# Taking the rows of a last quantized stage one by one on the previous stage's PSUM banks

### What is the reference?

```python
x = x + jnp.tanh(g_xattn[3]) * _L3_xattn_ref(_layernorm(x, axis=-1), ctx_2048, ctx_2048)
x = x + jnp.tanh(g_ffn[3]) * _L3_ffn_ref(_layernorm(x, axis=-1), L3_ffn_gate_w, ...)
...
def bit_linear(x, w, b):
    gamma_x = jnp.clip(jnp.max(jnp.abs(x), axis=-1, keepdims=True), 1e-05, None)
    scale_x = 127.0 / gamma_x
    x_dq = jnp.clip(jnp.round(x * scale_x), -128.0, 127.0) / scale_x
    ...
    return jnp.einsum('bsd,hd->bsh', x_ste, w_ste) + b
gate = jax.nn.silu(bit_linear(x, gate_w, gate_b))
val = bit_linear(x, val_w, val_b)
return bit_linear(gate * val, out_w, out_b)
```

### What does the change do?

Row 0's moments come in the causal attention's group 7, its centring before the last weighting of the attention, its rounding before row 1's add. The peak is taken of x minus its mean and multiplied by the reciprocal root afterwards. The last stage works on the causal attention's PSUM banks, and is called from that stage's own programs. GpSimd splits the inverse into its three parts, row by row; ScalarE copies the transposed parts from PSUM, as VectorE did before. The dummy matmuls of the two joints go from 16 + 76 and 20 to 10 and 8.

```diff
@@ causal attention, VectorE @@
             if n == HALF + 3:
                 added(0)
+                dve.wait_ge(stats_done, 1)
+                bit.norm.sums(nc, dve, [0])
+        bit.centred(dve, 0)
         weighed(1)
+        bit.rounded_input(dve, 0)
         added(1)
         dve.wait_ge(stats_done, NT)
+        bit.vector(dve)
@@ causal attention, the other engines @@
             block_queries(nc.gpsimd, n, qbd_ready)
+        bit.gpsimd(pool)
...
         factors_taken(1)
+        bit.scalar(act)
...
         result(NT - 1)
-
-        keep_busy(nc, g, ps_s[0][:, 0], 8)
+        bit.tensor(pe)
@@ last stage, VectorE @@
+    def centred(self, dve, r):
+        nc, step = self.nc, self.step
+        step(nc.vector.tensor_scalar(self.cen[:, r], self.g.x[:, r], self.norm.mean(r), None, ALU.subtract))
+        step.on(nc.vector.tensor_reduce(self.peak[:, r:r + 1], self.cen[:, r], AX.X, ALU.max, apply_absolute_value=True))
+
+    def rounded_input(self, dve, r):
+        ...
+        norm.rooted(dve, r)
+        dve.wait_ge(self.steps, step.n)
+        step(nc.vector.tensor_scalar(top, self.peak[:, r:r + 1], rstd, 1e-5, ALU.mult, ALU.max))
+        nc.vector.reciprocal(per, top).then_inc(self.per_ready, 1)
+        dve.wait_ge(self.per_ready, r + 1)
+        step(nc.vector.scalar_tensor_tensor(factor, per, 127.0, rstd, ALU.mult, ALU.mult))
+        nc.vector.tensor_scalar(self.rnd[:, r], self.cen[:, r], factor, MAGIC_ROUND, ALU.mult,
+                                ALU.add).then_inc(self.q_ready, 1)
+
+    def scales(self, dve, r):
+        ...
...
-        norm.on_vector(nc, dve)
-        inputs()
-        inverse_parts()
+        self.norm.sums(nc, dve, [1])
+        self.scales(dve, 0)
+        self.centred(dve, 1)
+        self.rounded_input(dve, 1)
+        self.scales(dve, 1)
         product(0, 0)
@@ last stage, ScalarE @@
+        queries(0)
+        inverses(0)
+        silu(0, 0)
+        queries(1)
+        silu(0, 1)
+        inverses(1)
+        silu(1, 0)
+        silu(1, 1)
@@ last stage, GpSimd @@
+            pool.wait_ge(self.per_ready, r + 1)
+            split(nc.gpsimd.tensor_scalar(inv, self.per[:, r:r + 1], 127.0, None, ALU.mult))
+            split(nc.gpsimd.tensor_copy(parts[:, 0], inv.to_broadcast([P, PARTS])))
+            split(nc.gpsimd.tensor_tensor(rest, inv, parts[:, 0, 0:1], ALU.subtract))
+            split(nc.gpsimd.tensor_copy(parts[:, 1], rest.to_broadcast([P, PARTS])))
+            split(nc.gpsimd.tensor_tensor(rest, rest, parts[:, 1, 0:1], ALU.subtract))
+            nc.gpsimd.tensor_copy(parts[:, 2], rest.to_broadcast([P, PARTS])).then_inc(self.parts_ready, 1)
...
+        self.norm.on_gpsimd(nc, pool, g, [0])
+        pool.wait_ge(self.bias_gated, 1)
+        with_bias(0)
+        inverse_parts(0)
+        self.norm.on_gpsimd(nc, pool, g, [1])
+        inverse_parts(1)
+        with_bias(1)
@@ last stage, TensorE @@
-        keep_busy(nc, g, ps_g[0][:, 0:C], 38)
+        queries(0)
+        keep_busy(nc, g, ps_g[0], 5)
         gate(0, 0)
         value(0, 0)
+        inverses(0)
         gate(0, 1)
...
+        queries(1)
+        inverses(1)
+        gate(1, 0)
...
-        keep_busy(nc, g, bank_q[:].rearrange("p j t -> p (j t)"), 10)
+        keep_busy(nc, g, self.bank_q, 4)
```

More of the change, by code:

```diff
@@ L127, in __init__, with sums @@
         self.summed = self.base
-    def on_vector(self, nc, dve, tiles=None, beside=()):
-        tiles = range(self.n) if tiles is None else tiles
+    def sums(self, nc, dve, tiles):
         for r in tiles:
@@ L138, in on_vector, with rooted @@
                                 ALU.mult).then_inc(self.var_ready, len(tiles))
+    def rooted(self, dve, r):
+        dve.wait_ge(self.rstd_ready, self.base + r + 1)
+    def on_vector(self, nc, dve, tiles=None, beside=()):
+        self.sums(nc, dve, range(self.n) if tiles is None else tiles)
         for work in beside:
@@ L1947, in causal_attention_phase @@
     free = banks_f[0][:, 0:P]
+    bit = Bit(nc, Phase(nc, ctx, g.stretch, "bit"), g,
+              [bank[:].rearrange("p g t -> p (g t)") for bank in ps_s + ps_p]
+              + [bank[:].rearrange("p h b q -> p (h b q)") for bank in ps_o] + [bank[:] for bank in banks_f])
     tri_ready = ph.sem("tri_ready")
@@ L1987, in _ @@
             block_queries(nc.gpsimd, n, qbd_ready)
+        bit.gpsimd(pool)
+    @block.sync
+    def _(sp):
+        bit.sync(sp)
     @block.vector
@@ L2155 @@
 PARTS = 3
+NP = PARTS * PARTS
 BIT_NAMES = ("bit_gate_w", "bit_val_w", "bit_out_w")
 MAGIC_ROUND = 1.5 * 2.0 ** 23
[L2160 to L2217, removed]
@@ new lines, with __init__ @@
+class Bit:
+    def __init__(self, nc, ph, g, banks):
+        self.nc, self.g = nc, g
+        self.norm = Norm(ph, g.norms, g.stats, EPS)
+        self.cen = ph.sb("cen", [P, NT, C])
+        self.rnd = ph.sb("rnd", [P, NT, C])
+        self.qxt = ph.sb("qxt", [P, NT, CH, P], BF16)
+        self.peak = ph.sb("peak", [P, NT])
+        self.top = ph.sb("top", [P, NT])
+        self.per = ph.sb("per", [P, NT])
+        self.factor = ph.sb("factor", [P, NT])
+        self.inv = ph.sb("inv", [P, NT])
+        self.scale = ph.sb("scale", [P, NT, 2])
+        self.inv_rest = ph.sb("inv_rest", [P, NT])
+        self.inv_parts = ph.sb("inv_parts", [P, NT, PARTS, PARTS], BF16)
+        self.inv_rows = ph.sb("inv_rows", [NP, NT, P], BF16)
+        self.least = ph.sb("least", [P, NT])
+        self.out_scale = ph.sb("out_scale", [P, NT])
+        self.act_g, self.hid = (g.swi_raw[:].rearrange("p t w -> p (t w)")[:, n * NT * HID:(n + 1) * NT * HID]
+                                .rearrange("p (r w) -> p r w", r=NT) for n in range(2))
+        self.peaks_h = ph.sb("peaks_h", [P, NT, 2])
+        self.half_size = ph.sb("half_size", [P, NT])
+        self.size_h = ph.sb("size_h", [P, NT])
+        self.inv_h = ph.sb("inv_h", [P, NT])
+        self.scale_h = ph.sb("scale_h", [P, NT])
+        self.qht = ph.sb("qht", [P, NT, HB, P], BF16)
+        self.gated_bias = ph.sb("gated_bias", [P, C])
+        self.base = ph.sb("base", [P, NT, C])
+        self.ps_g, self.ps_v = banks[0:2], banks[2:4]
+        self.ps_t = [bank.rearrange("p (j t) -> p j t", t=P) for bank in banks[4:6]]
+        self.ps_y, self.bank_q = banks[6:8]
+        self.ps_q = [bank[:, 0:C].rearrange("p (h t) -> p h t", h=CH) for bank in banks[6:8]]
+        self.ps_i = banks[4][0:NP].bitcast(BF16)[:, 0:NT * P].rearrange("p (r t) -> p r t", r=NT)
+        self.steps = ph.sem("steps")
+        self.per_ready = ph.sem("per_ready")
+        self.q_ready = ph.sem("q_ready")
+        self.qt_made = ph.sem("qt_made")
+        self.qt_ready = ph.sem("qt_ready")
+        self.scale_ready = ph.sem("scale_ready")
+        self.splitting = ph.sem("splitting")
+        self.parts_ready = ph.sem("parts_ready")
+        self.parts_made = ph.sem("parts_made")
+        self.inv_rows_ready = ph.sem("inv_rows_ready")
+        self.gate_made = ph.sem("gate_made")
+        self.val_made = ph.sem("val_made")
+        self.silu_ready = ph.sem("silu_ready")
+        self.hid_ready = ph.sem("hid_ready")
+        self.inv_h_ready = ph.sem("inv_h_ready")
+        self.h_ready = ph.sem("h_ready")
+        self.ht_made = ph.sem("ht_made")
+        self.ht_ready = ph.sem("ht_ready")
+        self.y_made = ph.sem("y_made")
+        self.bias_gated = ph.sem("bias_gated")
+        self.base_ready = ph.sem("base_ready")
+        self.step = Steps(nc.vector, self.steps)
+        self.split = Steps(nc.gpsimd, self.splitting)
+    @staticmethod
@@ L2235, in _ @@
-    def _(dve):
-        step = Steps(dve, steps)
-        def after(mark):
[L2239 to L2275, removed]
@@ new lines, in centred @@
+    def centred(self, dve, r):
[3 more added lines that the diff above has]
+    def rounded_input(self, dve, r):
+        nc, step, norm = self.nc, self.step, self.norm
+        top, per, factor, rstd = (t[:, r:r + 1] for t in (self.top, self.per, self.factor, norm.rstd))
+        norm.rooted(dve, r)
[6 more added lines that the diff above has]
+                                ALU.add).then_inc(self.q_ready, 1)
@@ new lines, in scales @@
+    def scales(self, dve, r):
+        nc, g, step = self.nc, self.g, self.step
+        nc.vector.tensor_scalar(self.scale[:, r], g.gw[:, 0:2], self.top[:, r:r + 1], 1.0 / 127.0, ALU.mult,
+                                ALU.mult).then_inc(self.scale_ready, 1)
+        step.on(nc.vector.tensor_scalar(self.least[:, r:r + 1], self.per[:, r:r + 1], g.gw_inv[:, 1:2], 1e-5, ALU.mult,
+                                        ALU.mult))
+        dve.wait_ge(self.scale_ready, r + 1)
+        step.on(nc.vector.tensor_scalar(self.out_scale[:, r:r + 1], self.scale[:, r, 1:2], g.gw[:, 2:3], g.gates[:, 7:8],
+                                        ALU.mult, ALU.mult))
@@ L2277, in product, with vector @@
+    def vector(self, dve):
+        nc, g, step = self.nc, self.g, self.step
```

(164 more changed lines are left out.)

29 lines of the change are left out of this document (14 added, 15 removed).

### What does the profiler show before the change?

One profiled execution on the slowest core, in us unless ns is written; L12 is line 12 of the kernel. 1 busy time (PEld: TensorE's weight loads), 2 busy tenths in 40 slices (PEclk: granted clock), 3 DMA queues, 4 the chain that ended last, 5 costly groups with the idle time before them and its releaser, 6 DMA issues.

```text
span 242.5 us, 6221 instructions; the slowest of 8 cores (239.0 to 242.5 us)
## 1 busy us (share of the span) xinstructions
PE 215.4 (89%) x2503; PEld 183.9 (76%) x2503; DVE 165.1 (68%) x396; ACT 130.7 (54%) x272; POOL 101.3 (42%) x113
## 2 busy tenths in 40 slices
PE   0075999899999999999999999999999979999893
PEld 0072389887979999999998877665899968889252
DVE  0796999754755777554656889988566655676791
ACT  2196770354627476465557357776786147771332
POOL 1377101299530099888840039950100179001300
PEclk9996799999999999999999999999999999999999
DMA  5999999999540007542000860001100000000001
GB/s 90 292 365 302 353 328 310 365 322 309 172 131 5 0 14 221 168 163 88 3 0 0 255 209 4 3 1 6 5 0 0 3 0 3 5 3 3 0 3 43
DMA packets 11740, 27.55 MB, mean 114 GB/s; under 512 B 4094, under 2 KB 5246, under 8 KB 10688
## 3 DMA queue, kind: packets, MB, share of 16 engines
q1 hardware_dynamic: 11472, 26.33, 34.7%
q0 software_dynamic: 240, 0.83, 1.1%
HBM read 26.86 MB, written 0.26 MB: 112 GB/s over the span
## 4 chain that ended last, share of the span: by engine, by line
PE 63%; DVE 16%; POOL 8%; ACT 6%; issue 4%; DMA 3%; DVEq 0%; POOLq 0%; ACTq 0%
PE moe_ps_g L1425 8%; PE moe_ps_u L1425 7%; PE moe_ps_y L1448 6%; PE ca_ps_s L1814 3%; DMA wkv_xs<-in_x_all 3%; PE ca_ps_o L1826 2%; PE ca_ps_m L1793 2%; ACT causal_prob L2067 2%; PE swi_ps_g L1425 2%; PE ret_ps_bank L189 2%; POOL experts_low L886 2%; PE ca_ps_q L1840 2%; PE causal_ps_s L2096 2%; PE swi_ps_u L1425 2%; ACT wkv_e L396 2%
## 5 line engine op out<-in xcount | busy, mean ns | idle before, releaser
L1297 POOL TENSOR_TENSOR experts_low<-ahead_moe_raw,experts_high 128x768 fp32r<-128x768 f32 x18 | 35.1, 1968 | 19.7 <-ACT experts_high L1244 19.7
L189 PE MATMUL wkv_ps_free<-all_ones_bf 128*128 128x128 bf16 x280 | 18.4, 230 | 13.0 <-POOL wkv_shift L472 13.0
L189 PEld LDWEIGHTS wkv_ps_free<-all_ones_bf 128*128 128x128 bf16 x280 | 17.7, 104 | 13.4 <-issue 13.4
L1668 DVE TENSOR_REDUCE ca_neg_max<-ca_ps_m 128x2 fp32r<-128x512 f32 x32 | 20.5, 684 | 2.5 <-PE ca_ps_m L1793 2.4
L1745 ACT ACTIVATE ca_prob<-ca_ps_s 128x512 f32<-128x512 f32 x32 | 16.9, 599 | 7.3 <-PE ca_ps_s L1814 6.9
L1342 DVE TENSOR_TENSOR moe_hid_l<-moe_hid,moe_hid_h 128x512 fp32r<-128x512 f32 x12 | 14.3, 1197 | 7.5 <-ACT moe_hid_h L1278 7.4
L886 POOL TENSOR_TENSOR experts_low<-ahead_moe_raw,experts_high 128x768 fp32r<-128x768 f32 x8 | 16.2, 2055 | 1.2 <-DVE ret_yn L846 1.0
L1244 ACT CAST experts_high<-ahead_moe_raw 128x768 fp32r<-128x768 f32 x18 | 14.9, 830 | 1.9 <-PE moe_ps_y L1448 1.9
L1306 DVE TENSOR_TENSOR moe_silu<-moe_silu,moe_ps_u 128x512 f32<-128x512 f32 x12 | 8.2, 686 | 10.7 <-ACT moe_silu L1250 10.7
L1448 PE MATMUL moe_ps_y<-experts_high,moe_hid_h 128*128 128x256 f32 x52 | 14.8, 285 | 0.4 <-DVE moe_hid_l L1386 0.4
L2067 ACT ACTIVATE causal_prob<-causal_ps_s,causal_neg 128x128 f32<-128x128 f32 x32 | 11.3, 369 | 6.5 <-DVE causal_neg L2000 6.4
(11 more groups left out here) (395 smaller groups left out, 645.0 us busy)
## 6 DMA issues: line engine op xcount, KB each, us to landing
ahead_moe_raw<-in_moe_w SPq DMA_DIRECT2D x13, 768.0 KB, 6.1
swi_w_swi_raw<-in_swi_w SPq DMA_DIRECT2D x1, 2304.0 KB, 10.9
wkv_xs<-in_x_all SPq DMA_DIRECT2D x4, 512.0 KB, 8.7
all_v<-in_ctx SPq DMA_DIRECT2D x2, 1024.0 KB, 13.5
all_vt<-in_ctx_t SPq DMA_DIRECT2D x1, 2048.0 KB, 25.0
all_bit_wq<-in_ca_k SPq DMA_DIRECT2D x1, 1024.0 KB, 18.6
ahead_ret_pack<-in_ret_pack SPq DMA_DIRECT2D x1, 1024.0 KB, 21.3
all_bit_raw<-in_bit_gate_w SPq DMA_DIRECT2D x1, 1024.0 KB, 22.9
```

What stands on the lines that cost most here:

```text
L189: nc.tensor.matmul(bank[:, 0:P], g.ones_bf[:], g.ones_bf[:], start=True, stop=True)
L1297: nc.gpsimd.tensor_tensor(g.low[:, t % ring], g.moe_raw[:, t % RAW], g.high[:, t % ring], ALU.subtract).then_inc(low_ready, 1)
L1668: nc.vector.tensor_reduce(neg_max[:, u % 2, :, m, MAXROW:MAXROW + 1], ps_m[(NBLK * u + m) % 3][:], AX.X, ALU.max, negate=True).then_inc(ma ...
```

### How fast was the old version?

| | before |
|---|---|
| time, median of 2 (lowest to highest) | 242.54 us (242.15 to 242.93) |
| time of the profiled execution | 244.36 us |
| its span, slowest core (core 4) | 242.5 us |
| spans of all cores | 239.0 to 242.5 us |
| granted clock of the cores | 0.985 to 1.000 |
| busy: PE, DVE, ACT, POOL | 89%, 68%, 54%, 42% |
| chain that ended last, by engine | PE 63%, DVE 16%, POOL 8%, ACT 6% |

### What was predicted before the run?

VectorE was taken to bound the last stage: first product at 224.4 instead of 228.70 us, then 7.4 us and the same tail, gain 4.3 us, less 0.3 us for GpSimd, about 4.0; predicted 238.5 us, range 237.0 to 240.8.

### Did it help?

Faster: a run takes 0.89% less time than it did.

| | before | after |
|---|---|---|
| time, median (lowest to highest) | 242.98 us (241.20 to 268.88), 36 executions | 241.46 us (238.35 to 270.71), 37 executions |
| ratio after to before | | 0.9911, 95% interval 0.9888 to 0.9934 |
| profiled execution, its span | 244.36 us, 242.5 us (core 4) | 239.21 us, 237.4 us (core 3) |
| add of row 1 to the last add, slowest core | 19.3 us | 17.3 us |
| the same, cores whose clock stayed up | 18.9 to 19.3 us (all eight) | 14.6 us (the other seven) |

The medians contain executions in which some cores were held at a lower clock throughout, as happens to both kernels; the ratio leaves them out, the 23 executions of the changed kernel that enter it have a median of 240.31 us, and by the ratio the change brings 2.2 us (0.0089 of 242.98).

What follows compares the result with a forecast made beforehand.

Steps and rivals of the forecast that it cites:

- from there 7.4 us of VectorE work and the same tail follow, so the gain is 4.3 us: Last stage, from row 1's first gate-value product on: VectorE work and tail unchanged, so its earlier start gains 4.3 us.
- TensorE's matmuls of row 1 end before their products are due: Last stage, row 1: TensorE's matmuls finish before VectorE needs them for the products; no size given.
- VectorE works almost without a gap up to the first product, but for a wait for GpSimd's root: Kernel before, 219.55 to 228.70 us: VectorE nearly packed with steps the matmuls need, except one wait for GpSimd.
- Row 0's pieces go into idle time ahead of row 1's add: Row 0's centring, peak, factor and rounding move largely into idle time, 0.98 us just before that add, delaying it 0.3 us.
- The first product starts 4.55 us behind row 1's add: Last stage: after the add at 219.85, VectorE's listed steps put the first gate-value product at 224.4 instead of 228.70 us.
- VectorE's work from the first product to row 1's rounding stays as it was: Last stage, gate-value products to rounding of row 1's hidden values: part of the 7.4 us of VectorE work taken as following.
- GpSimd beside VectorE costs 0.3 us: Last stage: the new split keeps GpSimd beside VectorE longer, costing 0.3 us and leaving a gain of about 4.0 us.
- The rival by which this stretching would meet twelve operations: All twelve small operations on VectorE's path stretch by 0.6 us each: 7.2 us more, end at 245.4 us; no separate chance.

### Why the prediction came out wrong

The forecast was 238.5 us, 4.0 us less than before, with 237.0 to 240.8 us as its range. Measured were 241.46 us in the median, above that range, and a ratio of 0.9911, which is 2.2 us, little more than half of the forecast gain. The direction was right and the size was not.

**The main cause of the measured outcome.** Falls of TensorE's clock from 2.4 to 1.2 GHz in the last stage, in some of the eight cores, keep back some 1.8 us of what the change saves. The change shortens the last stage from 18.9 to 19.3 us to 14.6 us, counted from row 1's add at the end of the attention to the last add of the kernel, in the seven cores of the profiled execution that keep their clock. But in about every fourth record of a core (72 of 272, against 2 of 80 in a repeat of the kernel before) the mean granted clock was 0.984 or less; in the one such core of the profiled execution, TensorE fell to 1.2 GHz in the last stage and 2.68 us were lost there, and two more cores with such a fall in another profiled execution took as long (17.2 us for the stage). The kernel's time is that of the slowest of eight cores, and in 21 of 24 executions that was one with a lowered clock (median span of such cores 237.8 us, of the others 235.2 us). The slowest core's median span was 238.25 us in these 24; over the other cores alone it would have been 236.45 us. That is 1.8 us, and 4.0 forecast less 2.2 measured is 1.8 us. (The slowest of fewer cores is earlier by chance too, but not by much: with the added dummies of the next sentence the slowest of all eight had a median of 236.65 us.) With 16 more dummy matmuls in the last stage, so that TensorE had work for 1.97 us instead of 1.54 us of a 2 us stretch around row 1's inverse, the changed kernel took 238.50 us (ratio 0.9828, 0.9790 to 0.9866) and no slowest core had a lowered clock. That the falls cost the gain is shown; what lets them come is not. The changed kernel without 18 of its dummies, in other places, took 238.59 us (ratio 0.9832, 0.9800 to 0.9864) with 5 of 32 records lowered, and why it too is quick stays open.

**The step that failed** is "from there 7.4 us of VectorE work and the same tail follow, so the gain is 4.3 us", with its companion that TensorE's matmuls of row 1 end before their products are due. The second holds at full clock. At half clock VectorE waited 0.76 and 0.66 us for them in the slowest core, and row 1's rounding came 1.6 us late; then the dummies and row 0's transposes, also at half speed, stood in front of row 1's, which cost 1.1 us more. The prediction named the dummy matmuls as TensorE's filling and did not ask what they kept up, nor what a chance of a fall in one core means for the slowest of eight. With the old arrangement and the new, small number of dummies the kernel took 247.95 us (ratio 1.0209, 1.0161 to 1.0257), and the clock fell in all eight profiled cores: the dummies were what held the clock in the kernel before.

**VectorE works almost without a gap up to the first product, but for a wait for GpSimd's root**: misread. The trace of the kernel before has it wait 1.34 us for a SiLU right ahead of that product, behind biases that wait for the transposed inverse. The order by rows removed this wait too: the first product of the changed kernel has none.

**Row 0's pieces go into idle time ahead of row 1's add**: right. They were forecast to push that add back by 0.3 us; from row 0's add to row 1's it was 5.02 us before and 5.10 us after, so 0.08 us.

**The first product starts 4.55 us behind row 1's add** (224.4 less 219.85), not 9.15: a little too late. It was 3.98 us. The moments took 0.28 us and not 0.6, and row 0's and row 1's three scales 0.45 us each and not 0.6.

**VectorE's work from the first product to row 1's rounding stays as it was**, as the sum takes it: off by 0.5 us even at full clock (7.43 us against 6.93), since ScalarE's order now has an eviction ahead of the second SiLU, and the second product waits 0.42 us. Together these steps made 4.7 us in a core whose clock stayed up, set against the slowest core of before, and 4.3 us against the four cores of before that took 18.9 us; 4.3 was forecast.

**GpSimd beside VectorE costs 0.3 us**: not seen. The tiny operations of 0.77 us had run beside 256 wide two-input adds on GpSimd; beside the split's operations of 0.2 us, the same one, now on a single column, took 0.21 us. In four of the eight cores of the kernel before the first of the two took only 0.22 us; there the adds began just as it ended. The rival by which this stretching would meet twelve operations and end at 245.4 us did not come about.

The Trainium skill, "TensorE: Matmul & The Clock Gate", section "A second HAM failure mode: psum-queue depth-cycling", tells of a kernel whose short rests between groups of matmuls were enough to make the clock swing between its two states. The rows here agree in kind, as far as the cores that fell go: the longest wait of TensorE between row 1's add and the fall was 0.35 us. The seven cores that kept their clock had the same waits.

### What carries over to other kernels?

A dummy matmul that fills a wait is part of what the useful ones cost: when a change shortens the wait and drops the dummies with it, look whether the new order has short waits and try dummies just there, where TensorE waits anyway, and try without the others, for the number of dummies did not decide here. Forecast the slowest of the cores, not one of them: a loss of 2.7 us in every fourth core is a loss in nearly every execution of eight. And compare cores from the same event on (here the last add ahead of the changed stage), since starts differed by 3 us, more than the change brought.

### What did the runs show of the hardware that was not expected?

No long rest came before the falls: TensorE had 1.54 us of work in 2 us, 2.00 in the 2 us ahead of them, no wait over 0.35 us, and the clock fell at 222.4 us in one core, at about 223.9 us in another and near 237.5 us in a third, which had run late, each 6.0 to 6.4 us behind row 1's add. Seven cores of the first one's execution with the same order of work, and waits of the same length, kept the clock. Ten dummies of some 56 ns (76 of them took 4.24 us in the kernel before) took the share of records with a lowered clock from 9 of 26 to 3 of 38. Yet leaving 18 dummies out in two other places raised neither that share (5 of 32) nor the time, although the wait at row 1's inverse stayed open, so the number of dummies does not decide alone; what does was not found.

GpSimd did six operations on one to three columns, with the waits between them, in 1.59 us (215.85 to 217.44 us in core 3), beside VectorE and without a trace in VectorE's durations.
